# Graph attention with a layer norm on eight cores: the closing rounds of the row blocks, with one round less between a block's sums and its later steps

## The chip, the cores and the metric

The kernel runs on all 8 cores of one Trainium2 chip, each core on its own rows. The time is the device time in microseconds (us) of the slowest core, as the median of 3 runs. The engines are written as in the profile: PE is TensorE (its weight loads are PEld), DVE is VectorE, ACT is ScalarE, POOL is GpSimd and SP is SyncE.

## The reference

The input x has 8192 rows of 128 numbers, and adj is an 8192 x 8192 matrix of zeros and ones. W, b_W, a_vec and b_a are the parameters of one attention layer.

```
h = x @ W.T + b_W
e = (h @ a1)[:, None] + (h @ a2)[None, :] + b_a
e = where(e > 0, e, 0.2 * e)
attention = softmax(where(adj > 0, e, -9e15), axis=1)
y = x + attention @ h
out = (y - mean(y)) / sqrt(var(y) + 1e-5)      # per row
```

## The kernel before

Each core owns 1024 rows of the output, in 8 blocks of 128 (BLOCKS = 8). It walks over the 8192 columns in 64 tiles of 128. The exponential of e splits into a factor of the row and a factor of the column, with one pair of factors for e > 0 and another for e below. So for each tile DVE and ACT make two masks from adj and from the sign of e, and PE multiplies the masks with columns of x that carry the column factors. The sums of block b stand in bank b of PSUM, in `acc_pos(b)` and `acc_neg(b)`.

For the first 58 tiles PE takes all eight blocks of a tile. For the last 6 tiles (LAST = 6) the order is turned round: PE takes block 0 with all 6 tiles, then block 1, and so on (`for b in range(BLOCKS)` at L579). With that loop the closing rounds begin. Round b is the stretch in which PE makes the last sums of block b, and in which the engines do the later steps of blocks that are done. These steps are, for one block n:

1. ACT `scale` (L433, writes `scaled`): the positive sums times the row factor.
2. DVE `combine` (L861, `high`) adds the negative sums, `row_sums` (L868, `num`) the low parts, and `inverse` (L873, `rden`) takes the reciprocal of the row sum.
3. PE `turn` (L570) transposes `num`. ACT `turned_out` (L439, `num_t`) copies the result to SBUF. PE `apply_w` (L574) multiplies it with W, in two passes.
4. DVE `add_up` (L882, `y`) divides by the row sum and adds x. `moments` (L887, `stats`) and `gather` (L892, `mv`) give mean and variance.
5. ACT `deviation` (L444) takes the square root. DVE `inverse_deviation` (L897) takes its reciprocal and `shift` (L907) the shift of the norm.
6. ACT `norm` (L452, `o`) writes the result. For the last block DVE does it in `last_norm` (L902). SP stores each block when its norm is done.

Each engine executes its instructions in the order in which they are written; there is no scheduler. Between engines, and between two dependent instructions of one engine, stand semaphore waits. `closing(b, lag)` gives the block b - lag where that is a block of this core, and nothing otherwise, so a lag of 3 means that a step runs three rounds after the sums of its block.

In round 2 DVE also computes a flag that tells whether the numbers are in range (`largest_square`, L781, and `range_flag`, L791 to L798). At the end a flag on empty rows follows (`none`, L935; `flags`, L937 and L940; `far_flag`, L942, with one small product on PE at L597). If either flag is set, slower code would run; it isn't with these inputs.

Of the kernel before, what the change touches and what calls it, by code (L numbers as in the profile page):

```python
# [64 lines left out]
def gat_rows(nc, adj_t, x_groups, params, out):  # L65
# [10 lines left out]
    with ctx:  # L76
# [254 lines left out]
        def _(act):  # L331
# [124 lines left out]
            for b in range(BLOCKS + 4):  # L456
                if b < BLOCKS:
                    scale(b)
                for n in closing(b, 4):
                    deviation(n)  # L460
                for n in closing(b, 2):
                    turned_out(n, n)
                for n in closing(b, 5):
                    norm(n, n)

# [17 lines left out]
        def _(pe):  # L483
# [95 lines left out]
            for b in range(BLOCKS):  # L579
# [5 lines left out]
                for n in closing(b, 3):  # L585
                    apply_w(n, n)
                for n in closing(b, 2):
                    turn(n, n)
            for b in range(BLOCKS, BLOCKS + 3):
                for n in closing(b, 3):  # L590
                    apply_w(n, n)
                for n in closing(b, 2):
                    turn(n, n)
                if b == BLOCKS + 1:
                    pe.wait_ge(any_none_done, 1)
                    pe.wait_ge(range_step, 9)
                    nc.tensor.matmul(psum[:, 0, PARTS:PARTS + 2], mean_of[:], flags[:, 0:2], start=True, stop=True).then_inc(flags_ps, 1)  # L597
# [32 lines left out]
        def _(dve):  # L630
# [279 lines left out]
            for b in range(BLOCKS + 4):  # L910
                if b < BLOCKS:
                    combine(b)
                for n in closing(b, 3):
                    add_up(n, n)
                if b < BLOCKS:
                    row_sums(b)
                for n in closing(b, 3):
                    moments(n)
                for n in closing(b, 4):
                    inverse_deviation(n)  # L920
                for n in closing(b, 3):
                    gather(n)
                for n in closing(b, 4):
                    if n < BLOCKS - 1:
                        shift(n)
                    else:
                        last_norm(n)
                if b < BLOCKS:
                    inverse(b)
# [3 lines left out]
                if b == BLOCKS - 1:  # L933
                    dve.wait_ge(rden_done, BLOCKS)
                    nc.vector.tensor_scalar(none[:], rden[:], NO_SUM, None, ALU.is_gt).then_inc(none_done, 1)  # L935
                    dve.wait_ge(none_done, 1)
# [125 lines left out]
```

## Time and profile before

| | us |
|---|---|
| median of 3 runs (lowest, highest) | 155.08 (154.78, 155.16) |
| the profiled execution, whole | 155.85 |
| its span on the slowest core, core 5 (all cores: 152.6 to 154.1) | 154.1 |
| busy on that core: PE, DVE, ACT | 136.5, 136.8, 129.8 |
| first and last start of L433, the scaling of a block's sums | 132.41, 143.73 |
| start of L902, the norm of the last block | 149.75 |

All times in the rows below are counted from the start of the span of core 5. The closing rounds and what follows them take the last 22 us of the span. After the last norm come its store and the end of the program, which the change doesn't touch. A difference of the closing part can be added to the span, to the profiled execution and to the median alike.

### The profile page before, as it was taken

What the parts mean: (1) busy time and instruction counts of PE and PEld (TensorE: products, weight loads), DVE (VectorE), ACT (ScalarE), POOL (GpSimd) and SP (SyncE); (2) the same over time, 40 slices, a digit from 0 to 9 for tenths busy, and PEclk for the clock granted to TensorE, in tenths of its full rate; (3) what the DMA queues carried; (4) which work ended last, traced back from release to release, by engine and by line L of the source; (5) the groups of instructions that cost most, each with busy time, mean ns of one, the idle gap of its engine ahead of it and who ended that gap; (6) DMA issues with size and microseconds to landing.
All of it is one profiled execution on the core that took longest, in us unless ns stands there. A gap on an engine that the chain in (4) does not pass through costs nothing.

```text
span 154.1 us, 4200 instructions; the slowest of 8 cores (152.6 to 154.1 us)
## 1 busy us (share of the span) xinstructions
PE 136.5 (89%) x1621; PEld 122.8 (80%) x1621; DVE 136.8 (89%) x356; ACT 129.8 (84%) x178; POOL 11.2 (7%) x26
## 2 busy tenths in 40 slices
PE   6898896979999599999999999999999998999620
PEld 1696785978888589899999999999999997899410
DVE  4359999999999999999996999999999999777880
ACT  3259998998987999999997999998999999536650
POOL 2000100202020000500400030030000000000000
PEclk9999999999999999999999999999999999999995
DMA  5799999999999999999999999999999400000111
GB/s 90 128 314 347 318 295 348 324 326 311 330 320 338 347 323 314 314 338 345 285 322 349 342 321 330 347 340 334 311 332 346 172 17 0 4 0 17 36 55 47
DMA packets 7512, 38.82 MB, mean 252 GB/s; under 512 B 832, under 2 KB 2112, under 8 KB 3520
## 3 DMA queue, kind: packets, MB, share of 16 engines
q1 hardware_dynamic: 7488, 38.51, 76.8%
q8 instruction: 14, 0.23, 0.7%
q14 instruction: 10, 0.08, 0.2%
HBM read 37.98 MB, written 0.52 MB: 250 GB/s over the span
## 4 chain that ended last, share of the span: by engine, by line
DVE 31%; DMA 18%; PE 8%; issue 7%; ACT 5%; DVEq 1%; ACTq 0%; SPq 0%
DMA adj_ring<-adj_t 18%; DVE edge L732 8%; DVE masks L737 6%; DVE parts L717 5%; DVE prod L682 4%; PE psum L537 3%; DVE masks L742 3%; PE psum L535 3%; ACT sign L358 3%; DVE scrap L656 2%; ACT edge L376 1%; DVE y L882 1%; PE psum L574 1%; DVE stats L887 1%; PE psum L570 0%
## 5 line engine op out<-in xcount | busy, mean ns | idle before, releaser
L535 PE MATMUL psum<-parts,masks 128*128 128x258 f16 x512 | 118.3, 273 | 7.3 <-DVE masks L742 4.2
L537 PE MATMUL psum<-parts,masks 128*128 128x129 f16 x1024 | 118.4, 221 | 0.0
L537 PEld LDWEIGHTS psum<-parts,masks 128*128 128x128 fp8e4 x1024 | 99.8, 97 | 6.7
L358 ACT ACTIVATE sign<-s_row,s_neg 128x1024 int8<-128x1024 f32 x63 | 68.4, 1136 | 0.0
L535 PEld LDWEIGHTS psum<-parts,masks 128*128 128x128 fp8e4 x512 | 50.3, 98 | 10.2 <-DVE masks L742 5.0
L732 DVE TENSOR_SCALAR edge<-adj_ring 128x1024 uint8<-128x1024 int32 (+1 forms) x31 | 27.6, 890 | 1.2 <-DMA adj_ring<-adj_t 1.2
L737 DVE SCALAR_TENSOR_TENSOR masks<-edge,sign 128x512 uint32<-128x512 uint32 (+1 forms) x33 | 22.3, 675 | 1.2 <-ACT edge L376 0.4
L376 ACT ACTIVATE edge<-adj_ring,half 128x1024 int8<-128x1024 int32 x19 | 21.6, 1135 | 0.9 <-DMA adj_ring<-adj_t 0.9
L742 DVE SCALAR_TENSOR_TENSOR masks<-edge,masks 128x512 uint32<-128x512 uint32 (+1 forms) x33 | 22.0, 667 | 0.3
L682 DVE TENSOR_TENSOR prod<-x_all,vk 128x1032 f32<-128x1032 f32 (+1 forms) x17 | 19.7, 1161 | 0.1
L717 DVE TENSOR_TENSOR parts<-prod,parts 128x1032 f16<-128x1032 f32 x15 | 18.4, 1224 | 0.0
L371 ACT CAST parts<-prod 128x1032 f16<-128x1032 f32 x15 | 15.8, 1054 | 1.5 <-DVE prod L682 1.5
L656 DVE SCALAR_TENSOR_TENSOR scrap<-x_all,w_row 128x128 f32<-128x128 f32 x60 | 14.3, 284 | 0.0
L328 POOL TENSOR_SCALAR vk<-v,tops 128x16 f32<-128x16 f32 (+1 forms) x8 | 5.7, 708 | 84.4 <-ACT v L350 84.4
L433 ACT ACTIVATE scaled<-psum,u 128x258 f32<-128x258 f32 x8 | 3.8, 476 | 6.2 <-PE psum L537 6.2
L391 ACT ACTIVATE scaled<-x_all 128x1032 f16<-128x1032 f32 x8 | 8.4, 1053 | 0.0
L487 PE MATMUL psum<-busy 128*128 128x512 f16 x15 | 5.9, 516 | 1.4 <-POOL busy L314 1.4
L574 PE MATMUL psum<-wt,num_t 128*128 128x128 f32 x16 | 3.7, 310 | 2.1 <-ACT num_t L439 2.1
L326 POOL COPY x_all<-tops 128x8 f32<-128x8 f32 (+1 forms) x8 | 4.8, 604 | 7.9 <-DVE tops L669 7.9
L861 DVE SCALAR_TENSOR_TENSOR high<-psum,u,scaled 128x129 f32<-128x129 f32 x8 | 2.8, 353 | 2.7 <-ACT scaled L433 2.7
L656 DVE DVE_READ_ACCUMULATOR scrap<-x_all,w_row 128x1 f32 x60 | 4.8, 80 | 0.0
L574 PEld LDWEIGHTS psum<-wt,num_t 128*128 128x128 f32 x16 | 2.4, 190 | 2.7 <-ACT num_t L439 2.7
(95 smaller groups left out, 72.8 us busy)
## 6 DMA issues: line engine op xcount, KB each, us to landing
adj_ring<-adj_t SPq DMA_DIRECT2D x31, 1024.0 KB, 25.9
x_all<-x_groups SPq DMA_DIRECT2D x7, 516.0 KB, 26.9
adj_ring<-adj_t SPq DMA_DIRECT2D x2, 512.0 KB, 8.9
x_all<-x_groups SPq DMA_DIRECT2D x2, 258.0 KB, 4.8
out<-o SPq DMA_DIRECT2D x8, 64.0 KB, 1.6
par<-params SPq DMA_DIRECT2D x1, 128.0 KB, 24.7
par<-params SPq DMA_DIRECT2D x1, 66.0 KB, 2.9
```

The costliest lines, as they stand in the source:

```text
L358: nc.scalar.activation(sign[:, p % SIGN_RING, k * R:(k + 1) * R], s1_row[:], ACT.Sign, bias=s2_neg[:, t:t + 1], scale=-1.0).then_inc(sign_ ...
L371: nc.scalar.copy(quad_parts(q, 0), prod[:, q % PROD_RING, :, :, :]).then_inc(hi_done, 1)
L376: nc.scalar.activation(edge8[:, p % SIGN_RING, R:PAIR * R], adj_ring[:, p % ADJ_RING, R:PAIR * R], ACT.Sign, bias=half[:], scale=-1.0).the ...
L391: nc.scalar.activation(square[:], x_all[:, g * GROUP:(g + 1) * GROUP, :].rearrange("p t d -> p (t d)"), ACT.Square, accum_out=x_sq[:, g:g ...
L535: nc.tensor.matmul(acc_pos(b), mask(0), part(0, 0, PARTS), start=(t == 0), stop=(t == TILES - 1), skip_group_check=True)
L537: last = nc.tensor.matmul(acc_neg(b), mask(1), part(1, lo, lo + DA), start=False, stop=(t == TILES - 1 and lo > 0), skip_group_check=True)
L656: nc.vector.scalar_tensor_tensor(scrap[:, t % SCRAPS, :], x_all[:, t, 0:D], -1.0, w2_row[:], ALU.mult, ALU.mult, accum_out=s2_neg[:, t:t + ...
L682: return nc.vector.tensor_tensor(out, x_all[:, lo:hi, :].rearrange("p t (a d) -> p t a d", a=1).to_broadcast([P, hi - lo, 2, DA]), vk[:, : ...
L717: nc.vector.tensor_tensor(quad_parts(q, DA), prod[:, q % PROD_RING, :, :, :], quad_parts(q, 0), ALU.subtract).then_inc(lo_done, 1)
L732: nc.vector.tensor_scalar(edge[:, p % SIGN_RING, cols], adj_ring[:, p % ADJ_RING, cols], 0.0, float(EDGE), ALU.is_gt, ALU.mult).then_inc(e ...
L737: return nc.vector.scalar_tensor_tensor(masks[:, p % MASK_RING, 0, words], edge32[:, p % SIGN_RING, words], EDGE * WORD, sign32[:, p % SIG ...
L742: return nc.vector.scalar_tensor_tensor(masks[:, p % MASK_RING, 1, words], edge32[:, p % SIGN_RING, words], EDGE * WORD, masks[:, p % MASK ...
```

## The change

The diff moves steps of the closing rounds to other rounds, and writes out the order of what remains after the last round. On PE `apply_w` goes from lag 3 to lag 2 and `turn` from 2 to 1. On ACT `deviation` goes from lag 4 to 3, `turned_out` from 2 to 1 and `norm` from 5 to 4. On DVE `add_up`, `moments` and `gather` keep lag 3 but stand ahead of `combine` of the round, as one piece; `inverse_deviation` and `shift` go from lag 4 to 3 and stand behind `inverse`. No instruction is added or removed.

```diff
@@ -453,15 +453,21 @@
             nc.scalar.activation(warm[:], eps[:], ACT.Sqrt)
-            for b in range(BLOCKS + 4):
-                if b < BLOCKS:
-                    scale(b)
+            for b in range(BLOCKS):
+                scale(b)
+                for n in closing(b, 3):
+                    deviation(n)
+                for n in closing(b, 1):
+                    turned_out(n, n)
                 for n in closing(b, 4):
-                    deviation(n)
-                for n in closing(b, 2):
-                    turned_out(n, n)
-                for n in closing(b, 5):
                     norm(n, n)
+            turned_out(BLOCKS - 1, BLOCKS - 1)
+            norm(BLOCKS - 4, BLOCKS - 4)
+            deviation(BLOCKS - 3)
+            deviation(BLOCKS - 2)
+            norm(BLOCKS - 3, BLOCKS - 3)
+            deviation(BLOCKS - 1)
+            norm(BLOCKS - 2, BLOCKS - 2)
             flag = end_flag(act)
             with act.If(flag > 0):
@@ -582,19 +588,16 @@
                         tile_ready(t)
                     last = tile_sums(t, b)
                 last.then_inc(acc_done, 1)
-                for n in closing(b, 3):
+                for n in closing(b, 2):
                     apply_w(n, n)
-                for n in closing(b, 2):
+                for n in closing(b, 1):
                     turn(n, n)
-            for b in range(BLOCKS, BLOCKS + 3):
-                for n in closing(b, 3):
-                    apply_w(n, n)
-                for n in closing(b, 2):
-                    turn(n, n)
-                if b == BLOCKS + 1:
-                    pe.wait_ge(any_none_done, 1)
-                    pe.wait_ge(range_step, 9)
-                    nc.tensor.matmul(psum[:, 0, PARTS:PARTS + 2], mean_of[:], flags[:, 0:2], start=True, stop=True).then_inc(flags_ps, 1)
+            apply_w(BLOCKS - 2, BLOCKS - 2)
+            turn(BLOCKS - 1, BLOCKS - 1)
+            apply_w(BLOCKS - 1, BLOCKS - 1)
+            pe.wait_ge(any_none_done, 1)
+            pe.wait_ge(range_step, 9)
+            nc.tensor.matmul(psum[:, 0, PARTS:PARTS + 2], mean_of[:], flags[:, 0:2], start=True, stop=True).then_inc(flags_ps, 1)
             flag = end_flag(pe)
             with pe.If(flag > 0):
@@ -907,39 +910,44 @@
                 nc.vector.scalar_tensor_tensor(mv[:, k, 3:4], mv[:, k, 0:1], -1.0, mv[:, k, 2:3], ALU.mult, ALU.mult).then_inc(shift_done, 1)
-            for b in range(BLOCKS + 4):
-                if b < BLOCKS:
-                    combine(b)
+            for b in range(BLOCKS):
                 for n in closing(b, 3):
                     add_up(n, n)
-                if b < BLOCKS:
-                    row_sums(b)
+                    moments(n)
+                    gather(n)
+                combine(b)
+                row_sums(b)
+                inverse(b)
                 for n in closing(b, 3):
-                    moments(n)
-                for n in closing(b, 4):
                     inverse_deviation(n)
-                for n in closing(b, 3):
-                    gather(n)
-                for n in closing(b, 4):
-                    if n < BLOCKS - 1:
-                        shift(n)
-                    else:
-                        last_norm(n)
-                if b < BLOCKS:
-                    inverse(b)
+                    if b == BLOCKS - 1:
+                        dve.wait_ge(rden_done, BLOCKS)
+                        nc.vector.tensor_scalar(none[:], rden[:], NO_SUM, None, ALU.is_gt).then_inc(none_done, 1)
+                    shift(n)
                 if b == 2:
                     largest_square()
                     range_flag()
-                if b == BLOCKS - 1:
-                    dve.wait_ge(rden_done, BLOCKS)
-                    nc.vector.tensor_scalar(none[:], rden[:], NO_SUM, None, ALU.is_gt).then_inc(none_done, 1)
-                    dve.wait_ge(none_done, 1)
-                    nc.vector.tensor_reduce(flags[:, 1:2], none[:], AX.X, ALU.max).then_inc(any_none_done, 1)
-                if b == BLOCKS + 1:
-                    dve.wait_ge(flags_ps, 1)
-                    nc.vector.tensor_scalar(flags[:, 2:4], psum[:, 0, PARTS:PARTS + 2], 0.0, None, ALU.is_gt).then_inc(flags_sb, 1)
-                    dve.wait_ge(flags_sb, 1)
-                    nc.vector.scalar_tensor_tensor(far_flag[:], flags[:, 2:3], 2.0, flags[:, 3:4], ALU.mult, ALU.max).then_inc(flag_done, 1)
+            add_up(BLOCKS - 3, BLOCKS - 3)
+            dve.wait_ge(none_done, 1)
+            nc.vector.tensor_reduce(flags[:, 1:2], none[:], AX.X, ALU.max).then_inc(any_none_done, 1)
+            moments(BLOCKS - 3)
+            gather(BLOCKS - 3)
+            add_up(BLOCKS - 2, BLOCKS - 2)
+            moments(BLOCKS - 2)
+            inverse_deviation(BLOCKS - 3)
+            add_up(BLOCKS - 1, BLOCKS - 1)
+            shift(BLOCKS - 3)
+            gather(BLOCKS - 2)
+            dve.wait_ge(flags_ps, 1)
+            nc.vector.tensor_scalar(flags[:, 2:4], psum[:, 0, PARTS:PARTS + 2], 0.0, None, ALU.is_gt).then_inc(flags_sb, 1)
+            moments(BLOCKS - 1)
+            dve.wait_ge(flags_sb, 1)
+            nc.vector.scalar_tensor_tensor(far_flag[:], flags[:, 2:3], 2.0, flags[:, 3:4], ALU.mult, ALU.max).then_inc(flag_done, 1)
+            gather(BLOCKS - 1)
+            inverse_deviation(BLOCKS - 2)
+            shift(BLOCKS - 2)
+            inverse_deviation(BLOCKS - 1)
+            last_norm(BLOCKS - 1)
             flag = end_flag(dve)
             with dve.If(flag > 0):
```

On DVE the first place is one full round, from the `high` of block 6 to that of block 7. Before, instructions of three different blocks alternate (the `y` and `stats` are those of block 3, the first `mv` is the reciprocal of block 2):

```order
L861 SCALAR_TENSOR_TENSOR high<-psum,u,scaled 128x129
L882 SCALAR_TENSOR_TENSOR y<-psum,rden,x_rows 128x128
L868 SCALAR_TENSOR_TENSOR num<-high,scaled 128x129
L887 BN_STATS stats<-y 128x6
L897 RECIPROCAL mv<-mv 128x1
L892 BN_AGGR mv<-stats 128x2
L907 SCALAR_TENSOR_TENSOR mv<-mv 128x1
L873 RECIPROCAL rden<-num 128x1
L861 SCALAR_TENSOR_TENSOR high<-psum,u,scaled 128x129
```

Now the same round reads (three lines were added above, so L864 is `high`, L871 `num`, L876 `rden`, L885 `y`, L890 `stats`, L895 `mv` from `stats`, L900 and L910 the reciprocal and the shift):

```order
L864 SCALAR_TENSOR_TENSOR high<-psum,u,scaled 128x129
L871 SCALAR_TENSOR_TENSOR num<-high,scaled 128x129
L876 RECIPROCAL rden<-num 128x1
L900 RECIPROCAL mv<-mv 128x1
L910 SCALAR_TENSOR_TENSOR mv<-mv 128x1
L885 SCALAR_TENSOR_TENSOR y<-psum,rden,x_rows 128x128
L890 BN_STATS stats<-y 128x6
L895 BN_AGGR mv<-stats 128x2
L864 SCALAR_TENSOR_TENSOR high<-psum,u,scaled 128x129
```

The eight instructions are the same, but `num` now stands right behind the `high` that it reads, `rden` right behind that `num`, the shift behind its reciprocal, and `stats` and `mv` behind the `y` that they read.

The second place is PE behind its last sums (the products L574 and turns L570 of the blocks that are left; L597 is the product of the flags). Before:

```order
L574 MATMUL psum<-wt,num_t 128x128
L570 MATMUL psum<-ident,num 128x128
L574 MATMUL psum<-wt,num_t 128x128
L570 MATMUL psum<-ident,num 128x128
L574 MATMUL psum<-wt,num_t 128x128
L570 MATMUL psum<-ident,num 128x128
L597 MATMUL psum<-flags,mean_of 128x2
L574 MATMUL psum<-wt,num_t 128x128
```

After, where L580 is the product and L576 the turn:

```order
L580 MATMUL psum<-wt,num_t 128x128
L576 MATMUL psum<-ident,num 128x128
L580 MATMUL psum<-wt,num_t 128x128
L576 MATMUL psum<-ident,num 128x128
L580 MATMUL psum<-wt,num_t 128x128
L600 MATMUL psum<-flags,mean_of 128x2
```

One pair of turn and product has left this place and stands in an earlier round, and the product of the flags is now last.

The third place is the end of DVE's work. Before, from the `y` of block 6 to that of block 7, it reads:

```order
L882 SCALAR_TENSOR_TENSOR y<-psum,rden,x_rows 128x128
L887 BN_STATS stats<-y 128x6
L897 RECIPROCAL mv<-mv 128x1
L892 BN_AGGR mv<-stats 128x2
L907 SCALAR_TENSOR_TENSOR mv<-mv 128x1
L940 TENSOR_SCALAR flags<-psum 128x2
L942 SCALAR_TENSOR_TENSOR far_flag<-flags 128x1
L882 SCALAR_TENSOR_TENSOR y<-psum,rden,x_rows 128x128
```

After, from the `y` of block 6 on (L942 and L945 are the two flag instructions here):

```order
L885 SCALAR_TENSOR_TENSOR y<-psum,rden,x_rows 128x128
L890 BN_STATS stats<-y 128x6
L900 RECIPROCAL mv<-mv 128x1
L885 SCALAR_TENSOR_TENSOR y<-psum,rden,x_rows 128x128
L910 SCALAR_TENSOR_TENSOR mv<-mv 128x1
L895 BN_AGGR mv<-stats 128x2
L942 TENSOR_SCALAR flags<-psum 128x2
L890 BN_STATS stats<-y 128x6
L945 SCALAR_TENSOR_TENSOR far_flag<-flags 128x1
L895 BN_AGGR mv<-stats 128x2
```

The `y` of block 7 now comes two instructions after the `stats` of block 6 and ahead of the two flag instructions. At this place the blocks alternate again.

## Rows read from the trace of the kernel before

**Rows 1.** Chain that ended last: start, duration, engine, tile written, line.

```profile
143.73 0.48 ACT scaled L433
...
149.22 0.30 ACT mv L444
...
149.75 0.34 DVE o L902
```

**Rows 2.** Timeline of ACT: start, duration, line, operation, and idle time before.

```profile
132.41 0.48 ACT L433 ACTIVATE scaled<-psum,u 128x258 f32<-128x258 f32 x1 [0.30 <-PE psum L537]
133.79 0.48 ACT L433 ACTIVATE scaled<-psum,u 128x258 f32<-128x258 f32 x1 [0.90 <-PE psum L537]
135.17 0.48 ACT L433 ACTIVATE scaled<-psum,u 128x258 f32<-128x258 f32 x1 [0.90 <-PE psum L537]
...
136.66 0.48 ACT L433 ACTIVATE scaled<-psum,u 128x258 f32<-128x258 f32 x1 [0.86 <-PE psum L537]
```

**Rows 3.** Timeline of DVE from the combining of block 6 to that of block 7.

```profile
142.55 0.35 DVE L861 SCALAR_TENSOR_TENSOR high<-psum,u,scaled 128x129 f32<-128x129 f32 x1 [0.42 <-ACT scaled L433]
142.82 0.34 DVE L882 SCALAR_TENSOR_TENSOR y<-psum,rden,x_rows 128x128 f32<-128x128 f32 x1
143.08 0.28 DVE L868 SCALAR_TENSOR_TENSOR num<-high,scaled 128x129 f32<-128x129 f32 x1
...
143.74 0.16 DVE L873 RECIPROCAL rden<-num 128x1 f32<-128x1 f32 x1
144.32 0.35 DVE L861 SCALAR_TENSOR_TENSOR high<-psum,u,scaled 128x129 f32<-128x129 f32 x1 [0.42 <-ACT scaled L433]
```

**Rows 4.** Timeline of DVE in round 0 and behind the last round.

```profile
133.00 0.35 DVE L861 SCALAR_TENSOR_TENSOR high<-psum,u,scaled 128x129 f32<-128x129 f32 x1 [0.19 <-ACT scaled L433]
...
133.39 0.30 DVE L868 SCALAR_TENSOR_TENSOR num<-high,scaled 128x129 f32<-128x129 f32 x1
...
133.72 0.16 DVE L873 RECIPROCAL rden<-num 128x1 f32<-128x1 f32 x1
...
146.10 0.35 DVE L882 SCALAR_TENSOR_TENSOR y<-psum,rden,x_rows 128x128 f32<-128x128 f32 x1
146.48 0.29 DVE L887 BATCH_NORM_STATS2 stats<-y 128x6 f32<-128x128 f32 x1
146.69 0.14 DVE L897 RECIPROCAL mv<-mv 128x1 f32<-128x1 f32 x1
146.81 0.18 DVE L892 BATCH_NORM_AGGREGATE mv<-stats 128x2 f32<-128x6 f32 x1
146.91 0.12 DVE L907 SCALAR_TENSOR_TENSOR mv<-mv 128x1 f32<-128x1 f32 x1
147.06 0.35 DVE L882 SCALAR_TENSOR_TENSOR y<-psum,rden,x_rows 128x128 f32<-128x128 f32 x1
...
149.55 0.16 DVE L897 RECIPROCAL mv<-mv 128x1 f32<-128x1 f32 x1 [0.32 <-ACT mv L444]
```

**Rows 5.** Timeline of DVE in round 2, with the range flag.

```profile
136.47 0.16 DVE L873 RECIPROCAL rden<-num 128x1 f32<-128x1 f32 x1
136.56 0.14 DVE L781 TENSOR_REDUCE range_part<-x_sq 128x1 f32<-128x8 f32 x1
...
137.39 0.16 DVE L798 SCALAR_TENSOR_TENSOR flags<-ranges 128x1 f32<-128x1 f32 x1
```

**Rows 6.** Timeline of PEld, ACT and PE: the first turn, and one product with its cause.

```profile
134.91 0.14 PEld L570 LDWEIGHTS psum<-ident,num 128*128 128x128 f32 x1
...
147.03 0.29 ACT L444 ACTIVATE mv<-mv,eps 128x1 f32<-128x1 f32 x1 [0.60 <-DVE mv L892]
...
147.53 0.49 PE L574 MATMUL psum<-wt,num_t 128*128 128x128 f32 x2 [0.73 <-ACT num_t L439]
```

**Rows 7.** Windows: stretch, us, busy (count) of PE, PEld, DVE, ACT, POOL, clock, DMA share, GB/s.

```profile
145.00:147.00 2.00, 0.91 (x7) 0.63 (x5) 1.87 (x13) 0.84 (x3) 0.00 (x0) 1.00 0.11 33
```

## The prediction

> **What bounds the kernel now.** I first read the chain of work that ended last. From the scaling of block 7 at 143.73 it runs through DVE, once through ACT's square root at 149.22, to the norm at 149.75 [rows 1]. So the last 6.02 us are a chain on DVE, and what stands ahead of 143.73 decides when it begins.
>
> Ahead of it I read the scalings of ACT as a clock of the rounds, since each starts when PE has finished the sums of a block. They are 1.38 us apart without extra work on PE (132.41, 133.79, 135.17), and 1.49 with one turn between them (136.66), so a turn costs 0.11 [rows 2]. In the later rounds, with a turn and a product, the period is 1.77 (142.55 to 144.32 on DVE, which follows the scaling) [rows 3]; the product costs 0.28. PE sets this period: DVE waits 0.42 us of every round for the scaling, and its eight instructions take 1.35 (142.55 to 143.74, plus the 0.16 of the last) [rows 3]. The reader is to keep this slack of 0.42 in mind.
>
> **The change, part by part.** S is the start of a scaling, h that of the `high` behind it; h is S + 0.59 when DVE is free (132.41 [rows 2], 133.00 [rows 4]).
>
> *PE.* One turn and one product more stand ahead of the sums of block 7: 0.39 later, if nothing waits. Something does. The turn of block 0 stands behind the sums of block 1 and needs `num` of block 0, which ends at 133.69 (133.39 + 0.30) [rows 4]; with some 0.04 for the signal, its weights load at 133.73. Before, the first turn loaded at 134.91, 0.26 ahead of the scaling at 135.17 [rows 2, 6]. The same place is now 133.53, so PE waits 0.20. Block 2 is scaled at 133.79 + 1.49 + 0.20 = 135.48 instead of 135.17, and h of block 2 is 136.07.
>
> *DVE, the round.* The order now puts dependent instructions next to each other. An instruction that doesn't need the one ahead starts before that one has ended: `y` 0.27 after `high`, `num` 0.26 after `y` [rows 3]. One that needs it starts some 0.03 after its end: `high` to `num` 0.39, `num` to `rden` 0.33, `y` to `stats` 0.38, `stats` to `mv` 0.33 (with the reciprocal inside) [rows 4], reciprocal to its user 0.20 (149.55 to 149.75) [rows 1, 4]. These five stand back to back in the new round: 0.39 + 0.33 + 0.20 + 0.38 + 0.33 = 1.63. Three joints remain that no row shows:
>
> - `rden` to the reciprocal: from 0.09 (`rden` to the next small instruction, 136.47 to 136.56 [rows 5]) to 0.16 (it waits for the end of `rden`); I take 0.10.
> - shift to `y`: from 0.05 to 0.16; I take the 0.15 that the pair took once (146.91 to 147.06) [rows 4].
> - `mv` to `high`: from 0.10 (`mv` to the shift) to 0.22 (its whole 0.18 and a signal) [rows 4]; I take 0.14, nearer to the first, as nothing is waited for.
>
> The round takes 1.63 + 0.39 = 2.02 on DVE, with 1.87 and 2.17 as ends. Both are above the 1.77 of PE, so DVE becomes the bound. The saving of a lag is paid for with the gaps that the alternating order had filled.
>
> A rule of the Trainium skill speaks against this: the page "VectorE: DVE Perf Modes", section "The DRAIN you can't avoid", reports that eight copies in a row took the same time with a semaphore after each as with one after the last, so that chaining costs nothing. By that rule the new order would leave DVE at 1.35 per round, and the first rival would hold. The pairs above disagree: 0.27 without need, 0.39 with it, behind the same `high`.
>
> *DVE, when this begins.* In round 2 the range flag follows `rden`: 136.07 + 0.72 = 136.79, its last instruction 0.92 later (136.47 to 137.39 [rows 5]) at 137.71. Before, this ran into the slack. Now `y` of block 0 stands behind it (0.09 to 0.19 later, I take 0.15) at 137.86, then `stats` (0.38), `mv` (0.33) and `high` (0.14): h of block 3 is 138.71 (138.61 to 138.83). PE alone would allow 135.48 + 1.77 + 0.59 = 137.84. DVE is 0.87 late and doesn't catch up. Four rounds later h of block 7 is 138.71 + 4 x 2.02 = 146.79, with ends at 138.61 + 4 x 1.87 = 146.09 and 138.83 + 4 x 2.17 = 147.51. Before it was 144.32 [rows 3]: 2.47 later.
>
> *What the waits queue up.* PE waits for DVE at each turn, a few tenths a round, and with it the sums behind the turn; this costs nothing as long as DVE is later still. ACT's square root now needs an `mv` of its own round, which starts 0.14 ahead of h; 0.22 later (146.81 [rows 4] to 147.03 [rows 6]) ACT goes on, at h + 0.08. Behind it are queued the copy of `num_t`, the norm and the next scaling. From the square root to the product that waits for that copy took 0.50 (147.03 to 147.53) [rows 6], so the product can start at h + 0.58, the turn behind it at about h + 0.9. The sums behind that turn take some 1.8 to their scaling and 0.59 to `high`: h + 3.3, two rounds on, where DVE arrives at h + 4.04. Even the short end leaves 0.4. No DMA changes its place; each store waits for its norm as before.
>
> *Behind the last round.* From h of block 7 DVE does: `num` 0.39, `rden` 0.33, reciprocal 0.10, shift 0.20 (`none` inside), `y` of block 5 0.15, `stats` 0.38 (a flag inside), `mv` 0.33, `y` of block 6 0.15, `stats` 0.38, reciprocal 0.21, `y` of block 7 0.12, shift 0.26, `mv` of block 6 0.10, flag 0.10, `stats` of block 7 0.10, `mv` 0.33. That is 3.63 by the same rows (0.10 for a small instruction behind another). Then ACT 0.22 later, 0.05 more because the norm of block 5 stands ahead of it, 0.33 to the reciprocal (149.22 to 149.55) [rows 1, 4] and 0.20 to the norm: 4.43, with 4.2 and 4.65 as ends by the same joints. Before it was 5.43 (144.32 to 149.75) [rows 1, 3]. Here the change gains 1.00, because `y` of block 7 no longer waits behind ACT and two flags. The products are early enough: the last one, by way of turn and copy, ends near h + 2.0, and its `y` comes at h + 2.74.
>
> *Sum.* The last norm starts at 146.79 + 4.43 = 151.22 instead of 149.75, 1.47 later (ends 150.29 and 152.16, or 0.54 and 2.41). What follows it stays. The profiled execution of 155.85, with a span of 154.1, would become 157.3. On the median of 155.08 that is 156.5.
>
> **Rivals.**
>
> *Faster: order costs nothing.* If the dependent pairs overlap in the new order as the others do, DVE stays near 1.35 per round, gains 0.42 a round on PE and has made up its 0.87 by block 6. Then h of block 7 is 135.48 + 5 x 1.77 + 0.59 = 144.92, the norm starts at 149.35, and the time falls by 0.40 to 154.7. For it speaks that the lag is really cut and the tail really shorter; against it the measured pairs. It decides below 1.65 per round, (149.75 - 4.43 - 138.71) / 4: there the loss ahead of the tail equals the gain in it. Chance 0.10.
>
> *No change.* Pairs cost part of what I count, about 1.6 to 1.75 per round, and the two halves cancel within 0.3% (0.47 us, about what a measurement of this kernel can tell from no change): 154.9 to 155.5. This lies below my lower end, so joints and pairs would all have to be shorter than every row. Chance 0.07.
>
> *Much slower: PE loses its clock.* PE now pauses in every round. If the granted clock fell from 2.4 to 1.2 GHz, the sums of 1.38 would take 2.76 and PE would be the bound at about 3.5 per round; from block 5 on this adds three times 1.5 to my sum: 161 us. Against it: from 145 to 147, PE busy 0.91 of 2 us with pauses near 0.9, the granted clock still was 1.00 [rows 7]. Chance 0.03.
>
> **How the numbers follow.** My forecast has 0.80; its own range by the ends of the joints is 155.6 to 157.5. The stretch from 155.5 to 157.4 holds most of it. What is left out are the three rivals at 0.20, in the main. Faster by over 0.3% 0.10, within 0.3% 0.08 with the shortest end of the forecast, slower 0.82.
>
> **What would show it.** The `high` of blocks 3 to 7 some 2.0 apart with no idle time ahead of them, and the scaling long done when they start; the first turn's load near 133.73 with PE idle by some 0.2 before; idle time of PE ahead of the turns of rounds 4 to 7; the last norm 4.4 after the last `high`. The forecast is wrong if the `high` still wait for ACT and stand 1.77 apart, or if the granted clock leaves 1.00 before the last sums.

## The result, and the profile after

| | before | changed |
|---|---|---|
| median of 5 runs each (lowest, highest), us | 155.06 (154.38, 155.16) | 156.36 (156.01, 156.52) |
| ratio, with its 95% interval | | 1.0074 (1.0056 to 1.0093) |
| span of the slowest core (all cores) | 154.1 (152.6 to 154.1) | 154.2 (152.9 to 154.2) |

The change made the kernel slower by 0.9 to 1.4 us. The spans hide this: in the profiled execution of before the slowest core began its first scaling at 132.41, in that of the changed kernel at 130.65, and over all cores and kernels of this study that start scatters from 129.3 to 133.9. So all stretches below are counted from the first scaling of their own core (S0) and are medians over the 8 cores of one profiled execution. Up to the `high` of block 7 the cores of a kernel agree within 0.03 us. From the last norm to the end they do not: 4.29 to 4.96 before and 4.61 to 5.31 in the changed kernel, so differences of a few tenths between such medians prove little. Medians of times, and ratios, leave out executions in the chip's slower state, here those over 1.5% above the fastest of their kernel.

| us | S0 to `high` of block 3 | block 3 to block 7 | block 7 to last norm | S0 to last norm | last norm to end | S0 to end |
|---|---|---|---|---|---|---|
| before | 5.07 | 6.84 | 5.43 | 17.34 | 4.49 | 21.92 |
| changed | 6.23 | 7.66 | 4.33 | 18.22 | 5.23 | 23.45 |

By the last column the change costs 1.53, a little more than the measured times have it.

The changed kernel's DVE, one full round from the `high` of block 4 (start, duration, line, operation, and idle time before where there is any):

```profile
138.77 0.34 DVE L864 SCALAR_TENSOR_TENSOR high<-psum,u,scaled 128x129 f32<-128x129 f32 x1
139.15 0.30 DVE L871 SCALAR_TENSOR_TENSOR num<-high,scaled 128x129 f32<-128x129 f32 x1
139.48 0.16 DVE L876 RECIPROCAL rden<-num 128x1 f32<-128x1 f32 x1
139.56 0.14 DVE L900 RECIPROCAL mv<-mv 128x1 f32<-128x1 f32 x1
139.74 0.16 DVE L910 SCALAR_TENSOR_TENSOR mv<-mv 128x1 f32<-128x1 f32 x1
139.86 0.35 DVE L885 SCALAR_TENSOR_TENSOR y<-psum,rden,x_rows 128x128 f32<-128x128 f32 x1
140.25 0.29 DVE L890 BATCH_NORM_STATS2 stats<-y 128x6 f32<-128x128 f32 x1
140.57 0.18 DVE L895 BATCH_NORM_AGGREGATE mv<-stats 128x2 f32<-128x6 f32 x1
140.67 0.34 DVE L864 SCALAR_TENSOR_TENSOR high<-psum,u,scaled 128x129 f32<-128x129 f32 x1
```

Against [rows 3] the idle time of 0.42 ahead of `high` is gone, and the round is 1.90 instead of 1.77. The eight instructions have hardly changed in duration; what has changed is that each starts after the end of the one it needs. A trap lies in the busy time of the same stretch (length, busy time and count of PE, PEld, DVE, ACT, POOL, then clock, DMA share and GB/s):

```profile
139.39:141.29 1.90, 1.90 (x23) 1.71 (x22) 1.73 (x9) 1.21 (x5) 0.00 (x0) 1.00 0.13 39
```

PE reads as busy for all of 1.90, since the ends of its matmuls are modelled. Only the start of the product shows whether it waited: 0.62 behind `high`, on the copy of `num_t`, in every round.

The end of the changed kernel's DVE:

```profile
147.89 0.14 DVE L945 SCALAR_TENSOR_TENSOR far_flag<-flags 128x1 int32<-128x1 f32 x1
...
148.66 0.16 DVE L900 RECIPROCAL mv<-mv 128x1 f32<-128x1 f32 x1 [0.21 <-ACT mv L444]
148.86 0.34 DVE L905 TENSOR_SCALAR o<-y,mv 128x128 f32<-128x128 f32 x1
```

The flag `far_flag` ends 0.83 ahead of the last norm, where before it was 1.49.

### The profile page after: what moved, and what is told of

Same layout as the page of the kernel before. It is cut to its first block, busy times and chain, and to the rows that moved or that the text cites. A ratio compares the mean times of both kernels' runs of the same rounds, so it can differ in the third digit from the quotient of the medians.

```text
span 154.2 us, 4200 instructions; the slowest of 8 cores (152.9 to 154.2 us)
## 1 busy us (share of the span) xinstructions
PE 137.1 (89%) x1621; PEld 123.4 (80%) x1621; DVE 138.1 (90%) x356; ACT 129.7 (84%) x178; POOL 10.8 (7%) x26
## 4 chain that ended last, share of the span: by engine, by line
PE 50%; DVE 14%; issue 3%; ACT 2%; DVEq 0%; ACTq 0%
PE psum L543 25%; PE psum L541 23%; DVE prod L685 2%; DVE edge L735 2%; DVE masks L745 2%; DVE parts L720 1%; PE psum L580 1%; DVE scrap L659 1%; DVE masks L740 1%; DVE y L885 1%; ACT o L452 1%; ACT num_t L439 1%; PE psum L576 0%; DVE stats L890 0%; ACT mv L444 0%
## 5 line engine op out<-in xcount | busy, mean ns | idle before, releaser
L444 ACT ACTIVATE mv<-mv,eps 128x1 f32<-128x1 f32 x8 | 2.3, 292 | 5.3 <-DVE mv L895 5.3
L580 PE MATMUL psum<-wt,num_t 128*128 128x128 f32 x16 | 4.1, 340 | 2.0 <-ACT num_t L439 2.0
L580 PEld LDWEIGHTS psum<-wt,num_t 128*128 128x128 f32 x16 | 2.6, 203 | 2.9 <-ACT num_t L439 2.6
```

## The experiments

Three theories were tested. First: the round got longer because DVE now has dependent instructions back to back, and one late range flag is never made up. Second, its rival: the smaller lag itself costs the time, whatever the order. Third, made after the result for the 0.7 behind the last norm: when the flag is known, the engines load the code at the branch on it (from memory, by DMA), and these loads delay the last stores. Times in tables are medians over the cores; ratios are against before, run on the same chip. The first four kernels ran on a chip whose counted runs of before reach from 155.07 to 157.35, so their intervals are wide and I judge them by the trace.

**The lags alone.** Every lag is one less, but DVE keeps the alternating order, and the range flag and the loop at the end stay.

```diff
-                for n in closing(b, 3):
+                for n in closing(b, 2):
                     apply_w(n, n)
...
                 combine(b)
-                for n in closing(b, 3):
+                for n in closing(b, 2):
                     add_up(n, n)
                 row_sums(b)
```

> The kernel before with every lag one round shorter (PE 2 and 1, ACT 3, 1 and 4, DVE 2 and 3), and DVE's alternating order inside a round and its loop behind the last round kept. Theory 1 (DVE's order of dependent instructions makes the rounds 1.90 long): the highs of blocks 4 to 7 are 1.77 apart again and wait for ACT; from the first scaling to the high of block 7 12.5 us (before 11.9, changed kernel 13.9), from there to the last norm 4.3 to 4.5, so the last norm starts 16.9 after the first scaling (before 17.3, changed 18.2) and the time is 154.4 to 154.9. Theory 2 (the shorter lag itself, by the waits of PE for the copy, makes the rounds 1.90 long): 1.90 stays, the last norm starts 18.2 after the first scaling, 156.2 to 156.5.

Measured: 155.74 us, ratio 0.9974 (0.9938 to 1.001). S0 to block 3 5.78, block 3 to 7 6.73, block 7 to the last norm 4.46, S0 to the last norm 16.97. Its DVE at two `high`, late in the rounds:

```profile
142.51 0.35 DVE L861 SCALAR_TENSOR_TENSOR high<-psum,u,scaled 128x129 f32<-128x129 f32 x1 [0.42 <-ACT scaled L433]
...
144.27 0.35 DVE L861 SCALAR_TENSOR_TENSOR high<-psum,u,scaled 128x129 f32<-128x129 f32 x1 [0.42 <-ACT scaled L433]
```

With the lags of the changed kernel the rounds are again 1.77, and DVE waits 0.42 for the scaling as in [rows 3]. The second theory falls: the lag costs 0.60 once, on PE (12.51 to the `high` of block 7 instead of 11.91; I had worked out 0.39 + 0.20), and gives back 0.97 at the end. Of the 0.37 by which the last norm is earlier only 0.06 reaches the end (21.86), and the interval of the ratio holds 1: in the time no gain shows.

**DVE's new order alone.** PE keeps its old lags, and so does the copy of `num_t`; DVE and the square root go as in the change. `y` then needs the product of its own round.

```diff
-            for b in range(BLOCKS + 4):
-                if b < BLOCKS:
-                    combine(b)
+            for b in range(BLOCKS):
                 for n in closing(b, 3):
                     add_up(n, n)
+                    moments(n)
+                    gather(n)
+                combine(b)
+                row_sums(b)
+                inverse(b)
```

> The changed kernel's order on DVE (with the square root and the norm on ACT as there), but PE's product and turn and the copy at the lags of the kernel before (3, 2 and 2). Theory 1: the highs of blocks 4 to 7 are 1.90 to 2.0 apart although PE has its old lag and its old place for the first turn; the last norm starts 18.0 to 18.6 after the first scaling, time 156.0 to 156.6. Theory 2: the rounds go back to 1.77, the last norm starts at most 17.4 after the first scaling, time 155.1 or less.

Measured: 159.12 us, 1.0176 (1.0114 to 1.0239). S0 to block 3 5.91, block 3 to 7 8.33, S0 to the last norm 19.40. DVE and PE of one round:

```profile
142.44 0.49 PE L581 MATMUL psum<-wt,num_t 128*128 128x128 f32 x2
...
142.79 0.16 DVE L913 SCALAR_TENSOR_TENSOR mv<-mv 128x1 f32<-128x1 f32 x1
143.07 0.35 DVE L888 SCALAR_TENSOR_TENSOR y<-psum,rden,x_rows 128x128 f32<-128x128 f32 x1
```

The shift and `y` are 0.28 apart, where the changed kernel has 0.12. DVE's own 1.90 comes back with the old lags, and on top of it 0.16 a round, since `y` waits for the product. The direction was expected, the size was not: I took this wait to be hidden. The rounds of 2.07 are DVE, copy and product in one ring.

**The range flag one round earlier**, in the changed kernel.

```diff
-                if b == 2:
+                if b == 1:
                     largest_square()
                     range_flag()
```

> The changed kernel with the range flag (six small instructions of DVE, 0.9 us) at the end of round 1 instead of round 2; nothing else. In round 1 DVE is idle for 0.8 us ahead of the next high. Theory 1 (DVE is the bound from round 2 on): the high of block 3 starts 0.7 to 0.8 earlier, all later highs too, and the time falls by 0.7 to 0.8 against the changed kernel, to about 155.5. If PE and ACT set the rounds (theory 2), nothing or less than 0.2 is gained.

Measured: 156.65 us, 1.0039 (1.0007 to 1.007). S0 to block 3 5.43 instead of 6.23, the rounds unchanged (7.67 for four), the last norm at 17.43. The 0.8 of the flag is never made up, as DVE has no slack left in any round. But the end comes only 0.41 earlier (23.04), as the stretch behind the last norm grew again, to 5.61. The interval of the ratio overlaps that of the changed kernel, so the fall of 0.7 to 0.8 that I expected in the time is not shown.

**The order at the end alone.** Lags and rounds of before; only what follows the last round is written out.

```diff
+            add_up(BLOCKS - 2, BLOCKS - 2)
+            add_up(BLOCKS - 1, BLOCKS - 1)
+            moments(BLOCKS - 2)
+            inverse_deviation(BLOCKS - 3)
+            moments(BLOCKS - 1)
+            gather(BLOCKS - 2)
+            shift(BLOCKS - 3)
+            gather(BLOCKS - 1)
...
+            inverse_deviation(BLOCKS - 1)
+            last_norm(BLOCKS - 1)
```

> The kernel before with its rounds untouched, but what remains behind the last round written out in one order for PE, ACT and DVE: the turns, copies and products of blocks 6 and 7 ahead of the square roots, and the instructions of two blocks alternating on DVE, flags between them. Theory 1 (the end gains by its order, not by the lag): from the high of block 7 to the last norm 4.4 to 4.7 instead of 5.43, time 154.1 to 154.5. If the shorter end of the changed kernel comes from the lag (one block less behind the last round), this stays at 5.2 to 5.4 and 155.0. For the stretch behind the last norm: if it grew in the changed kernel because the last three norms end within 0.8 us, it will be as long here (5.2); if not, about 4.5 as before.

Measured: 155.99 us, 0.9991 (0.9957 to 1.0024). From block 7 to the last norm 4.31, as in the changed kernel (4.33) and without any lag moved: the written order alone is enough for the gain at the end. The shorter lags alone gave nearly as much (4.46), so either will do. The last norm is 1.12 earlier than before, the end 0.08 (21.84). Behind the last norm it takes 5.62, with `far_flag` now 0.11 ahead of that norm. This result pointed to the third theory.

**No branches.** The changed kernel without the branches on the flag and without the slow code behind them, which isn't run with these inputs.

```diff
-            flag = end_flag(act)
-            with act.If(flag > 0):
...
-            flag = end_flag(sp)
-            with sp.If(flag > 0):
...
+            all_stored(1)
```

> The changed kernel without the slow code: the flag is still computed, but no engine reads it, and the branches and all that stands in them are left out (none of it runs with these inputs, so all that is timed of the computation is still done). Theory 3 (the stretch behind the last norm is long because the engines fetch code after the branch on the flag, and these fetches delay the last stores): stores land within 1.6 to 2 us of their issue, from the start of the last norm to the end of the span 3.0 to 3.5 us instead of 5.2, rounds and last norm as in the changed kernel, time 154.0 to 154.8. Rival (the last stores are slow because three of them come close together): the stretch stays at 5 us and the time at 156.0 to 156.5.

Measured: 155.68 us, 1.002 (1.0005 to 1.0035). S0 to the last norm is unchanged at 18.22, and from there to the end 3.58 instead of 5.23. The DMA traffic behind the last norms, first of the changed kernel (kind, packets, MB, share; issues, KB, median us to landing):

```profile
q14 instruction: 5, 0.04, 3.3%
q8 instruction: 2, 0.03, 2.1%
out<-o SPq DMA_DIRECT2D x3, 64.0 KB, 3.9
```

The same without branches:

```profile
q14 instruction: 1, 0.01, 1.1%
out<-o SPq DMA_DIRECT2D x3, 64.0 KB, 1.6
```

Six of seven instruction loads are gone. In the changed kernel four of the seven start 1.1 to 1.9 behind the start of the last norm, with the last two stores on their way; two start after the span has ended. The median of the last three stores lands in 1.6 instead of 3.9 on the cores shown. It is the last store that the end follows, by 0.46 to 0.73 in the changed kernel and by 0.48 here. SP issues it at the same time in both, and over the eight cores it takes 3.25 to 3.94 to land in the changed kernel and 1.81 to 3.20 without branches. The theory holds for the trace. The time fell less than expected, but clear of noise: the intervals of 1.002 and of the changed kernel's 1.0074 lie apart. The Trainium skill, "Runtime: NRT & Kernel Launch", section "Instruction fetch mechanics", says that a taken branch whose target isn't in the engine's instruction memory forces a DMA fetch. These loads agree with it, and here stores that don't wait for the branch land later as well. That the two share the DMA engines is how I explain it; no run shows the way in which they meet.

**The flag late.** The changed kernel with both flag instructions behind the last norm.

```diff
-            dve.wait_ge(flags_sb, 1)
-            nc.vector.scalar_tensor_tensor(far_flag[:], flags[:, 2:3], 2.0, flags[:, 3:4], ALU.mult, ALU.max).then_inc(flag_done, 1)
...
             last_norm(BLOCKS - 1)
...
+            dve.wait_ge(flags_sb, 1)
+            nc.vector.scalar_tensor_tensor(far_flag[:], flags[:, 2:3], 2.0, flags[:, 3:4], ALU.mult, ALU.max).then_inc(flag_done, 1)
```

> The changed kernel with the two flag instructions of DVE moved behind the last norm; nothing else. Theory 3: the flag is set 1.4 us later after the first scaling, the last norm stays or starts 0.1 earlier, and the span ends about 6 us after the flag as in all kernels so far, so the stretch behind the last norm grows from 5.2 to 6.3 or more, and the time to 157 to 157.8. Rival (the end follows the last norm, by stores that come close together): the stretch stays at 5.2, time 156.0 to 156.5.

Measured: 157.14 us, 1.0116 (1.0096 to 1.0136). From the last norm to the end 5.76. The flag came 1.44 later and the end 0.53. The stores no longer set the end: the last lands 1.5 to 2.8 ahead of it on the eight cores, where it was 0.5 to 0.7 in the changed kernel. So the loads behind the branch are a path of their own, some 5.15 from flag to end here.

**The flag early**, in the changed kernel and in the one with the order at the end alone. If the end followed the flag at a fixed distance, both should gain.

```diff
+            dve.wait_ge(flags_ps, 1)
+            nc.vector.tensor_scalar(flags[:, 2:4], psum[:, 0, PARTS:PARTS + 2], 0.0, None, ALU.is_gt).then_inc(flags_sb, 1)
             add_up(BLOCKS - 2, BLOCKS - 2)
+            dve.wait_ge(flags_sb, 1)
+            nc.vector.scalar_tensor_tensor(far_flag[:], flags[:, 2:3], 2.0, flags[:, 3:4], ALU.mult, ALU.max).then_inc(flag_done, 1)
```

> The changed kernel with the flag earlier: the reduction, the small product on PE and the two flag instructions each moved up by some places, nothing else. Theory 3: the flag is set 16.2 to 16.5 us after the first scaling instead of 17.4, the last norm starts at the same time or up to 0.15 later, and the span ends about 6 us after the flag, so the stretch behind the last norm falls from 5.2 to 4.2 to 4.5 and the time by 0.7 to 1.0, to about 155.5. Rival (the end follows the last norm): no gain or 0.1 slower.

> The kernel before with its rounds untouched and the end written out as in the run with the order of the end alone, but the flag ahead of the last two additions, 1.3 us earlier than there. Theory 3: the flag is set 14.7 to 15.1 us after the first scaling (before 15.85), the last norm starts 16.5 to 16.9 after it (before 17.34), and the span ends about 6 us after the flag, 20.7 to 21.2 after the first scaling (before 21.9): 0.7 to 1.1 us faster than before. Rival (the end follows the last norm): 5.5 behind it, 22.2, no gain.

Measured: 157.40 us, 1.0115 (1.0088 to 1.0142), and 156.66 us, 1.0087 (1.0063 to 1.011): both slower, and my expectation was wrong. In the changed kernel the flag ended 0.88 earlier, yet on its two slowest cores the end was 24.9 behind S0. The other six end at 23.2 to 23.6, about as in the changed kernel; in the kernel with the end order one core ends at 25.25 and the others at 21.4 to 23.0. The time is that of the slowest core. The last stores of the slowest core, with the flag early in the changed kernel (SP's issues as one row, with start and length, and the last norm):

```profile
144.18 7.89 SPq L289 DMA_DIRECT2D out<-o  x6
...
149.64 0.34 DVE L905 TENSOR_SCALAR o<-y,mv 128x128 f32<-128x128 f32 x1
```

The same rows of the changed kernel, whose norm stands above:

```profile
148.47 1.63 SPq L289 DMA_DIRECT2D out<-o  x3
```

There SP's last issue is over at 150.10, 0.90 behind the norm's end; with the early flag at 152.07, 2.09 behind it. On the two cores shown the code loads start 1.8 and 1.95 behind the flag, and with the early flag SP still has stores to issue then. The delay lies in one issue: the last but one takes 1.24 to 1.94 over the eight cores, where an issue takes 0.33 otherwise. The kernel before has it too, on seven of its eight cores, since its flag ends 1.48 or more ahead of the last norm. On its slowest core the last issue reads:

```profile
150.66 0.98 SPq L289 DMA_DIRECT2D out<-o  x1
```

So in before the loads meet SP's last issue (0.98 to 2.38 on those seven cores), and in the changed kernel, where each issue takes 0.33, the landing of the last stores. A law "the end is the flag plus 6" is refuted. Why an issue takes longer there wasn't taken apart.

**Before, and the order at the end alone, without branches** (the same cut as above in both; the code that isn't run is left out).

> The kernel before without the branches on the flag and without the slow code behind them (the code that isn't run with these inputs is left out; all else as before). Theory (loading the code behind the branch delays the last stores, and in the changed kernel more than before, because there the flag is set 0.82 us ahead of the last norm instead of 1.49): from the first scaling to the last norm 17.34 as before; from the last norm to the end 3.2 to 4.3 as in the changed kernel without branches, so some 1.0 less than before against 1.7 less for the changed kernel; 154.2 to 154.9 us, and the changed kernel without branches slower than this one by 0.87 (the later last norm alone), not by 1.5. Rival (the changed kernel's stores stand closer together and land later for that reason): this kernel's stretch behind the last norm is again 0.7 shorter than that of the changed kernel without branches, at 2.8, and the time is 153.5 to 154.0.

> Rounds of before, the written-out order at the end, and no branches and no slow code (left out). Theory: the end order starts the last norm 16.22 after the first scaling, and without code to load the end comes 3.2 to 4.4 behind it instead of 5.5 to 6.0, so some 1.1 earlier than in the kernel before without branches: 153.0 to 153.9 us. Rival (something else fixes the end, about 5.7 behind the flag or 21.8 behind the first scaling, and the order at the end is worth nothing in any case): 22 behind the first scaling, 154.5 to 155.3 us, no better than the kernel before without branches.

| us | S0 to last norm | last norm to end | S0 to end | time | ratio |
|---|---|---|---|---|---|
| before, no branches | 17.45 | 4.10 | 21.48 | 155.17 | 0.9988 (0.9961 to 1.0016) |
| end order, no branches | 16.21 | 4.14 | 20.35 | 154.35 | 0.9947 (0.9919 to 0.9976) |
| changed, no branches | 18.22 | 3.58 | 21.80 | 155.68 | 1.002 (1.0005 to 1.0035) |

Leaving out the branches shortens the stretch behind the last norm by 0.4 in before and by 1.65 in the changed kernel, so in the trace they cost the change more than they cost before, as the third theory has it. The rival, stores that stand too close, wanted before's stretch 0.7 below the changed kernel's; it is 0.5 above, with cores from 3.25 to 4.66 and from 3.19 to 4.58, so no such difference shows. The issue of the last store now takes 0.33 on every core of before as well. With the branches gone in both, the changed kernel is slower by 0.3% instead of 0.74%, by a ratio of ratios across two chips; from the two intervals I estimate that of the 0.3% at 0.0 to 0.6%, which touches that of the change (0.56 to 0.93%). In these two runs the expected time was missed: 155.17 for 154.2 to 154.9, and 154.35 for 153.0 to 153.9. The profiled execution is 2.4 and 2.8 us longer than the span of its slowest core there, and 1.7 to 1.9 in all other kernels. What fills that time the trace doesn't show, and before without branches is no faster than before by its interval, so the time that the branches cost is not settled; the end order does gain 1.13 in the trace and 0.8 in the median once nothing collides with it.

**All that paid.** Lags one less with the alternating order, the range flag in round 1, and a written-out end; branches and slow code are kept.

```diff
                 combine(b)
-                for n in closing(b, 3):
+                for n in closing(b, 2):
                     add_up(n, n)
                 row_sums(b)
...
-                if b == 2:
+                if b == 1:
                     largest_square()
                     range_flag()
...
+            add_up(BLOCKS - 1, BLOCKS - 1)
+            moments(BLOCKS - 1)
+            inverse_deviation(BLOCKS - 2)
```

> All parts that paid: every lag one less with the alternating order of before, the range flag in round 1, and a written-out end; branches and slow code kept. By the runs so far: PE bounds the rounds at 1.77, block 7's combining is 12.4 to 12.6 behind the first scaling (11.91 before, as one turn and product more stand ahead of it), the last norm 16.6 to 17.0, and the code behind the branch eats what this gains: the end 22.0 to 22.5 behind the first scaling, 155.2 to 156.0 us, within 0.4% of before. Rival (the gains add up: 0.36 by the lags alone and 0.5 by an earlier flag): the end 21.4 behind the first scaling, 154.3 to 154.9 us.

Measured: 154.51 us, 0.9947 (0.9921 to 0.9974): faster than both kernels, and faster than I expected; the rival, that the gains add up, held. S0 to block 7 12.50, block 7 to the last norm 3.79, S0 to the last norm 16.29, then 5.14 to the end (21.44, before 21.92). A round of its DVE:

```profile
141.56 0.35 DVE L864 SCALAR_TENSOR_TENSOR high<-psum,u,scaled 128x129 f32<-128x129 f32 x1 [0.42 <-ACT scaled L433]
141.82 0.34 DVE L885 SCALAR_TENSOR_TENSOR y<-psum,rden,x_rows 128x128 f32<-128x128 f32 x1
142.08 0.28 DVE L871 SCALAR_TENSOR_TENSOR num<-high,scaled 128x129 f32<-128x129 f32 x1
...
142.75 0.15 DVE L876 RECIPROCAL rden<-num 128x1 f32<-128x1 f32 x1
143.32 0.35 DVE L864 SCALAR_TENSOR_TENSOR high<-psum,u,scaled 128x129 f32<-128x129 f32 x1 [0.42 <-ACT scaled L433]
```

What I had missed is the end: with `y` at lag 2 only two blocks are left behind the last `high`, so the way to the last norm is 3.79 where I reckoned with 4.2 to 4.4. The last norm is 1.05 earlier than before, and 0.48 of it reaches the end.

## Why the prediction was right or wrong

The forecast of 156.5 and the measured 156.36 lie close together, and that is in part luck: one step failed and one term was too large, and the two errors have opposite signs. The last norm came 0.59 less late than forecast, and the stretch behind it, forecast to stay, grew by 0.74.

**PE: right.** The first turn waits for `num`, and the third scaling comes 3.08 behind the first one (130.65); I had 3.07. In the changed kernel, PEld and ACT:

```profile
131.98 0.14 PEld L576 LDWEIGHTS psum<-ident,num 128*128 128x128 f32 x1 [0.17 <-DVE num L871]
...
133.73 0.48 ACT L433 ACTIVATE scaled<-psum,u 128x258 f32<-128x258 f32 x1 [1.07 <-PE psum L543]
```

**The range flag: right.** DVE in round 2 and into round 3 (L801 is its last instruction):

```profile
135.94 0.16 DVE L801 SCALAR_TENSOR_TENSOR flags<-ranges 128x1 f32<-128x1 f32 x1
136.06 0.35 DVE L885 SCALAR_TENSOR_TENSOR y<-psum,rden,x_rows 128x128 f32<-128x128 f32 x1
136.45 0.29 DVE L890 BATCH_NORM_STATS2 stats<-y 128x6 f32<-128x128 f32 x1
136.78 0.18 DVE L895 BATCH_NORM_AGGREGATE mv<-stats 128x2 f32<-128x6 f32 x1
136.87 0.34 DVE L864 SCALAR_TENSOR_TENSOR high<-psum,u,scaled 128x129 f32<-128x129 f32 x1
```

Block 3 follows S0 by 6.23; I had 6.30. The flag a round earlier takes 0.80 of this away and changes nothing else up to the last norm.

**The round on DVE: right in kind, too large.** DVE became the bound, but the round is 1.90 and not 2.02. The three joints that no row showed were 0.08, 0.12 and 0.10 where I took 0.10, 0.15 and 0.14, and the reciprocal to its user was 0.18 for 0.20; together 0.11. Two of the three lie at or below my short end, so the term of four rounds was 0.42 too large (7.66 for 8.08).

**ACT and PE in the rounds: right in substance.** The product starts 0.62 behind `high` (I had 0.58 for its earliest start) and no DVE instruction waits on PE up to the last `high`. The sign that I named, idle time of PE ahead of the turns, did not show: PE waits at the product, which stands ahead of the turn and needs the copy of `num_t`, and the profile shows idle time ahead of three products only (0.27, 1.36 and 0.36). In between the modelled ends cover it. The last two products:

```profile
145.15 0.49 PE L580 MATMUL psum<-wt,num_t 128*128 128x128 f32 x2 [1.36 <-ACT num_t L439]
...
146.10 0.77 PE L580 MATMUL psum<-wt,num_t 128*128 128x128 f32 x2 [0.36 <-ACT num_t L439]
```

The last round is 1.96, as its `y` starts 0.19 behind the shift instead of 0.12. The chain of waits puts that down to a product that ended just then, but it is the product of block 5 and this `y` is that of block 4. Block 4 is the first whose `y` takes a place that an earlier block has used, and DVE has one wait more ahead of it, for that block's norm (L256, 0.05, at 143.6 for the first time). The prediction had left this wait out.

**The end: right.** 4.33 from the last `high` to the last norm, for 4.43.

**"What follows it stays": wrong.** This step failed. By it the last norm, 0.88 later (1.47 forecast), would have cost 0.88 and the time would have been near 155.9. Measured, the stretch behind the norm went from 4.49 to 5.23; seven of its eight cores lie above all eight of before. SP's wait for the last store, in the changed kernel and on its slowest core (us in total, times, longest), and the landing of all stores (least, median, most):

```profile
SPq L295 <- DMA out<-o: 2.5, 1, 2.5
...
DMA to landing us min/median/max: 1.6/1.8/4.5
```

I had counted dependences alone and taken an unedited tail for an unchanged one. The flag stands nearer to the last norm now, and the code loads it sets off fall on the landing of the last stores; in before they fell on SP's last issue. Taking the branches away takes 1.65 of these 5.23. That the branches, with their loads, are the cause is shown for the changed kernel, in the trace and in the time; how the end follows the flag's place is not, since both an earlier and a later flag were slower.

**The rivals.** Order costs nothing: refuted, with the same eight instructions in 1.35 alternating and 1.90 back to back. The Trainium skill's "VectorE: DVE Perf Modes", section "The DRAIN you can't avoid", by which a semaphore behind each of eight copies costs nothing extra, doesn't carry over to these instructions; the measurement decides. No change: refuted by the interval. PE loses its clock: not in the rounds. It fell only behind the last sums (same columns as above):

```profile
140.00:145.00 5.00, 3.79 (x42) 3.18 (x40) 4.53 (x21) 2.86 (x12) 0.00 (x0) 1.00 0.16 43
145.00:146.00 1.00, 0.60 (x3) 0.36 (x3) 0.95 (x7) 0.71 (x4) 0.00 (x0) 1.00 0.00 0
146.00:148.00 2.00, 0.99 (x4) 0.91 (x4) 1.93 (x13) 0.97 (x5) 0.00 (x0) 0.54 0.22 66
```

At 0.54, near the level of 1.2 GHz, only the last product and the flags' product were left; the last product took 0.77 instead of 0.49, and its `y` was not due before 147.24.

## What to carry to other kernels

Before shortening a pipeline's lag, look at whether the order that comes with it still puts an independent instruction between each pair that depends on each other: with the alternating order the smaller lag brought the last norm forward by 0.37, with the dependent one it put it back by 0.88. Two of the three joints in which nothing is waited for came out at or below the lower bound here; a sum over many rounds multiplies each hundredth. And a part of the program that isn't edited can still change, when work that runs beside it has moved in time: here the code loads behind the branch, beside the last stores.

## What was not expected of the hardware

Of two DVE instructions on 128 x 128 elements, one that doesn't need the other starts 0.26 to 0.27 behind it, and one that does starts 0.38 to 0.39 behind it. In a round of eight instructions this makes 1.90 instead of 1.35. Engines that reach a branch load code, from 1.7 to 2.2 us behind the flag in the changed kernel and with the early flag. With these loads the last store took 3.25 to 3.94 us to land in the changed kernel, and 1.81 to 3.20 us without branches. Where they began ahead of SP's last issues, one issue took 0.98 to 2.38 us (before) or 1.24 to 1.94 us (flag early) instead of 0.33 us.
